# Down projection with seven block products instead of eight, in a two-stage quantized feed-forward kernel

## The diff under test

The rows of a chunk (two halves of 128), a pair of 128-deep slices of the inner dimension and the two halves of 512 output columns make a 2x2 by 2x2 block product. The change computes it by Strassen's seven products. For each of the 16 slice pairs of a chunk, GpSimd forms the five sums and differences of quantized activations (three instructions, bf16) behind the rounding, and TensorE does seven matmuls of 128x128x512 instead of eight: in a first pass three into banks 4, 5 and 6, over all 16 pairs; then VectorE and ScalarE combine the banks; then two passes of two matmuls on top of what stands in banks 4 and 5. The output quarters are added to the residual in six VectorE instructions per chunk, beside two for the combination and one ScalarE copy (four instructions before).

The seven forms of the weights (fp8) are made once, in the first stage's second chunk, by VectorE, ScalarE and GpSimd, written to DRAM, and from then on streamed from there: 57344 bytes per partition and chunk, in 16 blocks through four buffers of 4096 bytes, each refilled when its block's matmuls are done. That frees 16 KB per partition, and the h ring grows from 28 to 36 slots. The plan of steps is new: quantization in steps 2 to 9, block k of chunk c-1 in step k+4, blocks 12 to 15 in steps 0 to 3 of the chunk after; for the first chunk of the first stage all of it later (blocks 0 to 7 in steps 12 to 15, 8 to 15 in steps 0 to 3). The transposes of the quantized input move from bank 6 to bank 7, and the loads of the attention weights move in GpSimd's program order behind the forms of the first 15 chunks.

```diff
-RING = 28
+RING = 36
...
+    q_usual = [0, 0, 2, 2, 2, 2, 2, 2, 2, 2, 0, 0, 0, 0, 0, 0]
+    q_late = [0, 0, 0, 0, 0, 0, 0, 0, 0, 2, 3, 4, 4, 3, 0, 0]
...
+            step = {"blocks": [], "quant": [], "form": [], "comb": None, "pre": None, "mid": None, "fin": None}
             if c > 0:
-                n = min(q_at[p], NP - quantized)
-                step["quant"] = list(range(quantized, quantized + n))
-                quantized += n
-            if p == 1 and old is not None:
-                step["old"], old = old, None
-            for t2 in evac:
-                if t2 == 1 and c < NC:
-                    old = (c - 1, 1)
-                else:
-                    step["evac"].append(t2)
+                step["form"] = list(range(formed, done))
+                formed = done
+                done += (q_late if late else q_usual)[p]
+                step["quant"] = list(range(formed, done))
+            if late_first and c == 1:
+                if p >= 12:
+                    step["blocks"] = [(0, 2 * (p - 12)), (0, 2 * (p - 12) + 1)]
+            elif late_first and c == 2 and p < 4:
+                step["blocks"] = [(0, 8 + 2 * p), (0, 9 + 2 * p)]
+            elif p < 4 and c >= 2:
+                step["blocks"] = [(c - 2, 12 + p)]
+            elif p >= 4 and c >= 1:
+                step["blocks"] = [(c - 1, p - 4)]
+            if late_first and c == 2 and p < 4:
+                step[("comb", "pre", "mid", "none")[p]] = 0
+            if c >= 2 and p == 0 and not (late_first and c == 2):
+                step["mid"] = c - 2
+            if c >= 2 and p == 4:
+                step["fin"] = c - 2
+            if c >= 1 and p in (12, 13) and not late:
+                step["comb" if p == 12 else "pre"] = c - 1
...
+def block_prs(b):
+    if b < 8:
+        return 1, range(2 * b, 2 * b + 2)
+    return (2, range(4 * b - 32, 4 * b - 28)) if b < 12 else (3, range(4 * b - 48, 4 * b - 44))
+PASS_AT = {1: (0, 1536), 2: (24576, 1024), 3: (40960, 1024)}
+def block_span(b):
+    ps_, prs = block_prs(b)
+    o, w = PASS_AT[ps_]
+    return o + prs[0] * w, w * len(prs)
...
-        def down(f, c, t2, pr):
-            sl = ring(f, c, pr)
-            if pr == 0:
-                if t2 == 1:
-                    T.wait_ge(v_evac, (f, c, 0, 1))
-                elif c > 0:
-                    T.wait_ge(v_evac, (f, c - 1, 1, 1))
+        def down(f, c, b):
+            n = c * NP + b
+            W = WDF[n % 4]
+            one, prs = block_prs(b)
+            T.wait_ge(d_wdf[n % 4], (f, n))
+            if b == 0:
+                if c > 0:
+                    T.wait_ge(v_evac, (f, c - 1, "22"))
                 elif f == 1:
                     T.wait_ge(s_k2, NA * 8 - 1)
                     T.wait_ge(v_out, (NA - 1, 7))
-            T.wait_ge(s_round, (f, c, pr))
-            if c == 0 and t2 == 0:
-                if f == 0:
-                    tern_done(T, 2, pr)
+                bank6((f, c, "p"), v_comb)
+            if b == 8:
+                T.wait_ge(s_sx, (f, c))
+                T.wait_ge(v_comb, (f, c, "u"))
+            if b == 12:
+                T.wait_ge(v_evac, (f, c, "21"))
+            for pr in prs:
+                h = hf[ring(f, c, pr)]
+                o = (pr - prs[0]) * (1536 if one == 1 else 1024)
+                if one == 1:
+                    T.wait_ge(g_form, (f, c, pr))
+                    terms = ((5, h[:, 640:768], 0), (4, h[:, 512:640], 512), (6, h[:, 768:896], 1024))
+                elif one == 2:
+                    terms = ((4, h[:, 0:128], 512), (5, h[:, 384:512], 0))
                 else:
-                    T.wait_ge(d_rw[6], 0)
-            for i2 in range(2):
-                for hf in range(2):
-                    mm = te.matmul(out=bank(4 + hf), lhsT=hq[sl][:, i2, t2 * 128:(t2 + 1) * 128],
-                                   rhs=WD[:, 2 * pr + i2, hf * 512:(hf + 1) * 512],
-                                   start=(pr == 0 and i2 == 0), stop=(pr == NP - 1 and i2 == 1))
-            T.then_inc(mm, t_down, (f, c, t2, pr))
+                    terms = ((4, h[:, 128:256], 512), (5, h[:, 256:384], 0))
+                for bk, a, w in terms:
+                    mm = te.matmul(out=bank(bk), lhsT=a, rhs=W[:, o + w:o + w + 512],
+                                   start=(one == 1 and pr == 0),
+                                   stop=(pr == NP - 1), skip_group_check=(one > 1))
+            T.then_inc(mm, t_down, (f, c, b))
...
+    def sync_block(f, n):
+        if n >= NC * NP:
+            return
+        c, b = divmod(n, NP)
+        if n >= 4:
+            Y.wait_ge(t_down, (f,) + divmod(n - 4, NP))
+        elif f == 0:
+            for i in range(4):
+                for k in range(3):
+                    Y.wait_ge(d_f[i][k], dn_made[12 + i])
+        o, w = block_span(b)
+        Y.then_inc(sy.dma_start(out=WDF[n % 4][:, 0:w], in_=wdf_hbm.ap()[:, o:o + w]), d_wdf[n % 4], (f, n))
+    def sync_blocks(f, c, p):
+        for cc, b in plans[f][c, p]["blocks"]:
+            sync_block(f, cc * NP + b + 4)
...
+        def tile(j):
+            s = slots[dn_from[j]]
+            V.wait_ge(d_slot[dn_from[j]], loaded(2, j))
+            V.wait_ge(v_small, ("thr", 2))
+            small(ve.tensor_scalar(out=s[:, 0:D].bitcast(I32), in0=s[:, 0:D], scalar1=rsc[2], scalar2=None,
+                                   op0=ALU.mult), ("int", j))
+            V.wait_ge(v_small, ("int", j))
+            under_gone(V, 2, j)
+            V.then_inc(ve.tensor_scalar(out=fcols(j, 1, 5), in0=two(s[:, 0:D].bitcast(I32)), scalar1=-1.0, scalar2=1.0,
+                                        op0=ALU.max, op1=ALU.min, saturate=False), v_tern, (2, "tile", 2 * j))
+            tern(2, (2, "tile", 2 * j + 1), None, s[:, D:2 * D], True, j)
+        def forms43(j):
+            tern_done(V, 2, j)
+            V.then_inc(ve.tensor_tensor(out=fcols(j, 4, 1), in0=fcols(j, 0, 6), in1=fcols(j, 1, 1), op=ALU.subtract,
+                                         saturate=False),
+                       v_g, j)
...
-        def evac(f, c, t2):
-            for hf in range(2):
-                V.wait_ge(t_down, (f, c, t2, NP - 1))
-                V.wait_ge(v_small, ("cd", f, c))
+        def comb(f, c):
+            V.wait_ge(t_down, (f, c, 7))
+            V.wait_ge(s_sx, (f, c))
+            V.then_inc(ve.tensor_tensor(out=sX[:, :], in0=bank(5), in1=sX[:, :], op=ALU.add), v_comb, (f, c, "u"))
+            V.wait_ge(v_comb, (f, c, "u"))
+            V.then_inc(ve.tensor_tensor(out=pT[:, :], in0=bank(6), in1=sX[:, :], op=ALU.subtract),
+                       v_comb, (f, c, "p"))
+        def pre(f, c):
+            V.wait_ge(v_small, ("cd", f, c))
+            V.wait_ge(v_comb, (f, c, "p"))
+            for t2 in range(2):
                 V.wait_ge(d_xr[t2], (f, c))
-                V.then_inc(ve.scalar_tensor_tensor(out=xr[t2][:, hf * 512:(hf + 1) * 512], in0=bank(4 + hf),
-                                                   scalar=cdv[c % 2][:, t2:t2 + 1],
-                                                   in1=xr[t2][:, hf * 512:(hf + 1) * 512],
-                                                   op0=ALU.mult, op1=ALU.add), v_evac, (f, c, t2, hf))
+                q = xr[t2][:, t2 * 512:(t2 + 1) * 512]
+                V.then_inc(ve.scalar_tensor_tensor(out=q, in0=pT[:, :], scalar=cdv[c % 2][:, t2:t2 + 1], in1=q,
+                                                   op0=ALU.mult, op1=ALU.add), v_evac, (f, c, ("p1", "p2")[t2]))
+        def quarter(f, c, t2, hf_, key):
+            q = xr[t2][:, hf_ * 512:(hf_ + 1) * 512]
+            V.then_inc(ve.scalar_tensor_tensor(out=q, in0=bank(4 if hf_ else 5), scalar=cdv[c % 2][:, t2:t2 + 1],
+                                               in1=q, op0=ALU.mult, op1=ALU.add), v_evac, (f, c, key))
+        def mid(f, c):
+            V.wait_ge(t_down, (f, c, 11))
+            quarter(f, c, 0, 1, "12")
+            quarter(f, c, 1, 0, "21")
+        def fin(f, c):
+            V.wait_ge(t_down, (f, c, 15))
+            V.wait_ge(v_evac, (f, c, "21"))
+            quarter(f, c, 0, 0, "11")
+            quarter(f, c, 1, 1, "22")
             if f == 0:
-                V.wait_ge(v_evac, (f, c, t2, 1))
-                V.run(ve.bn_stats(out=yst[t2][:, 0:6], in_=xr[t2][:, 0:512]))
-                small(ve.bn_stats(out=yst[t2][:, 6:12], in_=xr[t2][:, 512:1024]), ("ystat", c, t2, 1))
-                V.wait_ge(v_small, ("ystat", c, t2, 1))
-                small(ve.bn_aggr(out=ymv[:, t2, :], in_=yst[t2]), ("yag", c, t2))
-                if t2 == 1:
-                    V.wait_ge(v_small, ("yag", c, 1))
-                    newton(("yn", c), ymv[:, :, 1], yve, yyy, ytt, (0, 1, 2))
-                    V.wait_ge(v_small, (("yn", c), "y", 2))
-                    V.run(ve.tensor_copy(out=rs_tab[:, 2 * c:2 * c + 2], in_=yyy))
-                    small(ve.scalar_tensor_tensor(out=nm_tab[:, 2 * c:2 * c + 2], in0=ymv[:, :, 0], scalar=-1.0,
```

(98 more changed lines are left out.)

313 lines of the change are left out of this document (146 added, 167 removed).

## The computation

```python
def _weight_quant(w):
    scale = 1.0 / jnp.clip(jnp.mean(jnp.abs(w)), 1e-05)
    wq = jnp.clip(jnp.round(w * scale), -1.0, 1.0) / scale
    return w + jax.lax.stop_gradient(wq - w)
def _act_quant(x):
    scale = 127.0 / jnp.clip(jnp.max(jnp.abs(x), axis=-1, keepdims=True), 1e-05)
    xq = jnp.clip(jnp.round(x * scale), -128.0, 127.0) / scale
    return x + jax.lax.stop_gradient(xq - x)
def _bitlinear(x, w):
    return jnp.einsum('bsi,oi->bso', _act_quant(x), _weight_quant(w))
gate = jax.nn.silu(_bitlinear(x, w_gate))      # the feed-forward block, 1024 -> 4096
up = _bitlinear(x, w_up)
return _bitlinear(gate * up, w_down)           # 4096 -> 1024
...
# the attention block
K = jnp.exp(_linear(x, Wk1, bk1))
S = jnp.cumsum(K * V, axis=1) / K_cum
Q = jax.nn.sigmoid(_linear(x, Wq1, bq1))
O_ar = S * Q
K2 = _ma_k_activation(_linear(qk2_in, Wk2, bk2))
S2 = jnp.cumsum(K2 * E, axis=1)
return _linear(O_ar + O_ma, Wproj, bproj)
...
x = L0_attn_x                                   # 8 x 4096 x 1024, float32
x = x + 0.5 * _L0_ffn_ref(_layernorm(x, axis=-1), L0_ffn_w_gate, L0_ffn_w_up, L0_ffn_w_down)
x = x + _L0_attn_ref(_layernorm(x, axis=-1), ...)
x = x + 0.5 * _L0_ffn_ref(_layernorm(x, axis=-1), L0_ffn_w_gate, L0_ffn_w_up, L0_ffn_w_down)
```

## The kernel as it stood

| quantity | value |
|---|---|
| time, median of 3 runs | 3716.08 us (3714.01 to 3717.12) |
| the profiled execution | 3714.19 us, span 3713.2 us |
| spans of the 8 cores | 3698.3 to 3713.2 us |
| TensorE busy | 3298.5 us (89%) |
| VectorE busy | 2512.2 us (68%) |
| ScalarE busy | 1819.2 us (49%) |
| GpSimd busy | 256.7 us (7%) |
| DMA | 253.50 MB, mean 68 GB/s |
| chain that ended last | PE 75%, DVE 10%, ACT 6% |
| down matmuls (L707) | 4096, 954.8 us busy |
| gate and up matmuls (L670, L685) | 8192 each, 998.4 and 985.6 us busy |

### One profiled run, no edit

How to read it: one execution, slowest core, us unless ns; L and a number is a source line. 1 busy time by engine, 2 the same in 40 slices (tenths; PEclk the granted TensorE clock), 3 DMA queues, 4 the chain that set the end, 5 groups by cost and what they waited for, 6 DMA issues and landing times.

```text
span 3713.2 us, 60865 instructions; the slowest of 8 cores (3698.3 to 3713.2 us)
## 1 busy us (share of the span) xinstructions
PE 3298.5 (89%) x23558; PEld 2302.6 (62%) x23558; DVE 2512.2 (68%) x4639; ACT 1819.2 (49%) x2492; POOL 256.7 (7%) x466
## 2 busy tenths in 40 slices
PE   0066899999999999987898895999999999999998
PEld 0055577777777777763344342777777777777775
DVE  1476677666666667756999996666666666666664
ACT  3667444444444444446888874344444444444442
POOL 0000000000000000002444442000000000000000
PEclk9988999999999999998999997999999999999999
DMA  6665311111101011134222213410111111101000
GB/s 204 215 193 170 137 35 35 35 35 39 43 35 41 35 35 39 44 77 87 97 80 80 104 70 120 133 35 35 35 35 39 42 35 41 35 35 52 35 24 35
DMA packets 82188, 253.50 MB, mean 68 GB/s; under 512 B 9201, under 2 KB 13297, under 8 KB 81394
## 3 DMA queue, kind: packets, MB, share of 16 engines
q1 hardware_dynamic: 77746, 241.22, 19.0%
q0 software_dynamic: 4160, 8.39, 1.5%
HBM read 195.05 MB, written 62.91 MB: 69 GB/s over the span
## 4 chain that ended last, share of the span: by engine, by line
PE 75%; DVE 10%; ACT 6%; issue 4%; DMA 3%; SPq 2%; DVEq 0%; POOL 0%; ACTq 0%; POOLq 0%
PE ps L707 24%; PE ps L685 21%; PE ps L670 21%; PE ps L772 5%; PE ps L792 2%; SPq L396 1%; PE ps L751 1%; PE ps L650 1%; ACT absscr L1274 1%; DVE hring L996 1%; DVE xr L1046 1%; DVE kk L1177 1%; DMA xrb<-x1s 1%; ACT stg L1274 1%; DVE stg L868 1%
## 5 line engine op out<-in xcount | busy, mean ns | idle before, releaser
L670 PE MATMUL ps<-aq,wg 128*128 128x256 bf16 x8192 | 998.4, 276 | 53.7 <-DVE pp L968 42.8
L685 PE MATMUL ps<-aq,wu 128*128 128x256 bf16 x8192 | 985.6, 274 | 18.8 <-DVE hring L996 13.1
L707 PE MATMUL ps<-wd,hring 128*128 128x512 fp8e4 x4096 | 954.8, 381 | 22.6 <-ACT hring L1346 10.7
L670 PEld LDWEIGHTS ps<-aq,wg 128*128 128x128 fp8e4 x8192 | 807.6, 99 | 225.7 <-issue 62.4
L685 PEld LDWEIGHTS ps<-aq,wu 128*128 128x128 fp8e4 x8192 | 803.9, 98 | 122.4 <-issue 25.7
L968 DVE TENSOR_TENSOR pp<-ps,cgb 128x512 f32<-128x512 f32 x512 | 352.5, 688 | 611.3 <-PE ps L670 608.8
L1342 ACT ACTIVATE pp<-pp 128x512 f32<-128x512 f32 x512 | 321.8, 629 | 899.0 <-DVE pp L968 896.1
L707 PEld LDWEIGHTS ps<-wd,hring 128*128 128x128 bf16 x4096 | 400.5, 98 | 426.7 <-issue 31.4
L996 DVE TENSOR_TENSOR hring<-ps,pp 128x512 f32<-128x512 f32 x512 | 352.7, 689 | 176.8 <-PE ps L685 132.7
L1350 ACT ACTIVATE pp<-hring 128x512 f32<-128x512 f32 x512 | 322.5, 630 | 297.3 <-DVE hring L996 297.3
L1346 ACT CAST hring<-tq 128x512 bf16<-128x512 int32 x512 | 311.8, 618 | 161.5 <-DVE tq L1037 161.5
(11 more groups left out here) (137 smaller groups left out, 2712.8 us busy)
## 6 DMA issues: line engine op xcount, KB each, us to landing
stg<-wut SPq DMA_DIRECT2D x20, 1024.0 KB, 8.2
xp<-x SPq DMA_DIRECT2D x32, 512.0 KB, 3.3
stg<-wgt SPq DMA_DIRECT2D x16, 1024.0 KB, 19.0
stg<-wdt SPq DMA_DIRECT2D x16, 1024.0 KB, 16.2
xr<-x SPq DMA_DIRECT2D x32, 512.0 KB, 3.8
x1s<-xr SPq DMA_DIRECT2D x32, 512.0 KB, 2.9
xt<-x1s SPq DMA_DIRECT2D x32, 512.0 KB, 5.9
xrb<-x1s SPq DMA_DIRECT2D x32, 512.0 KB, 3.9
```

The lines of the kernel that those rows point to most:

```text
L670: mm = te.matmul(out=ps[:, k, t2 * CT:(t2 + 1) * CT], lhsT=WG[:, ic, i0:i0 + 128], rhs=aq[c % 2][:, ic, :], start=(ic == 0), stop=(ic == 7))
L685: mm = te.matmul(out=ps[:, 2 + k, t2 * CT:(t2 + 1) * CT], lhsT=WU[:, ic, i0:i0 + 128], rhs=aq[c % 2][:, ic, :], start=(ic == 0), stop=(ic ...
L707: mm = te.matmul(out=bank(4 + hf), lhsT=hq[sl][:, i2, t2 * 128:(t2 + 1) * 128], rhs=WD[:, 2 * pr + i2, hf * 512:(hf + 1) * 512], start=(pr ...
```

## Forecast, written ahead of the run

TensorE was taken to set the pace in the steady part of both feed-forward stages, so removed matmuls shorten chunks fully. Sum: 3716 - 111 + 15 + 30 + 10 = 3660 us, 8 in 10 within 3603 to 3718.

## On the chip

Run time went up by 1.4%.

The changed kernel takes 3767.53 us (3766.09 to 3768.0), the kernel before 3716.08 us: a ratio of 1.0139 with a 95% interval of 1.0119 to 1.0159, so it is slower by 1.4%. The prediction was 3660 us. The profiled execution's span is 3765.9 us on core 5. Some executions had a lower granted clock on a part of the cores (one of the four of the kernel before, 3843.68 us, is left out of its median here), so the experiments are read by stretches of the trace beside their times.

What follows compares the result with a forecast made beforehand.

Steps and rivals of the forecast that it cites:

- stalls in the steady chunks: Both feed-forward stages: GpSimd's forms, 2 us each, two per 5.0 us step, mostly hidden; 0.5 us a chunk, 15 us.
- the tails: End of each stage: nothing hides 16 forms of 2 us, 32 us, replacing 64 matmuls of 16.05 us; +15 us each, 30.
- the start-up: First chunks: seven weight forms on top of VectorE's work, half the first chunk's down work put off; +10 us.
- VectorE's busy share as slack: Steady stages: VectorE busy only 70% and 68%, so four more passes of 0.74 us per chunk are hidden on average.
- The rival that I named: GpSimd and VectorE delay each other, forms exceed 4 us, each of 32 chunks waits 5 us: 3770 us; slower overall 0.14.
- "No wait" for the streamed weights: Weight streaming adds 235 MB, about 75 GB/s to 36; the start-up already moves 193, so no wait.

## Looking back

### Why the change made the kernel slower, and why the prediction of a gain was wrong

The matmuls were saved as the prediction had it: eight take 1.73 us before and after, and where nothing else interferes a chunk is 3.46 us shorter (85.07 to 81.61 us, with two down blocks put around the transposes). Over 32 chunks that is 111 us. The kernel took 3767.5 us instead of 3716, so 162 us came back, where the prediction had 55 (15 for stalls in the steady chunks, 30 for the tails, 10 for the start-up).

**The main cause: GpSimd's passes over the activations**, which form the sums and differences that the seven products need. With them left out, and as many matmuls of the same size, the kernel took 3708.05 us: 59.5 us less, and with the kernel before within 0.4% (ratio 0.9981, 0.996 to 1.0001). That is the whole of the 51.5 us by which the changed kernel is slower. 3.58 us in each steady chunk of the first stage are VectorE being held up, since the steady chunk stayed at 86.6 us when the passes ran with nobody waiting for them in it, and went to 83.07 without them. In the second tail they stand bare: 1.63 us a form, sixteen in a row, and the tail is 51.7 us without them, 67.3 with them. From one form to the next in the chain there, in the changed kernel:

```profile
3739.54 0.62 POOL hring L1594
...
3740.51 0.67 POOL hring L1599
3741.18 0.62 POOL hring L1594
```

**The premise that failed first: VectorE's busy share as slack.** The prediction read VectorE's 70% and 68% in the two steady stretches as room for four more passes and for whatever GpSimd did beside it, called the forms mostly hidden, and took 0.5 us of stalls a chunk, 15 us in all. Measured, this term is 3.58 us in each of 13 chunks of the first stage, 46.5 us. VectorE's quantizations lie in steps 2 to 9 of 16, and there a two-operand instruction in SBUF runs beside GpSimd's, at 0.80 us instead of 0.685, and a step of the square root on a 128x2 operand at 0.30 instead of 0.16; VectorE is busy 6.0 us a chunk more than without the forms. The price was 3.58 us in the first stage's steady chunks and none in the second's, where the same slowdown (0.774 us there) stayed hidden.

It took two things together. The prediction saw that the evacuations, the statistics of the output and the square root now meet in step 4 of the first stage, and gave them no price of their own. They put VectorE 5.0 us behind there (10.26 us from the gate product of step 3 to that of step 4, where the second stage has 5.22), with and without GpSimd's passes. Without the passes VectorE makes this up in the steps behind, and the chunk is 83.07 us; with the passes but without the statistics, in the second stage, it is 83.07 us too; with both it is 86.65.

The rival that I named, engines holding each other up, was right in kind; its condition (forms of over 4 us) was wrong, since a form takes 1.95 us and the loss is VectorE's. That its 3770 us lie beside the measured 3767.5 is luck: it has 5 us in each of 32 chunks, which with its own tails and start-up sums to 3805 us, and the runs show 3.58 us in the first stage alone.

**A term that the sum did not have: the cover of the transposes.** Before, two groups of down matmuls ran between the transposes of the next chunk's input and its first gate matmul. The new plan has its block ahead of the transposes, and nothing behind them, and TensorE waits for ScalarE's copy 31 times, 46.1 us in all (before 4 times, 10.9 us). With one block of down matmuls moved a step later and the next one put behind the transposes, all else kept, the kernel took 3729.89 us (ratio to before 1.0034, against 1.0139): 37.6 us less. The prediction's rows do not show it, but the trace before does, with eight down matmuls between the transposes and the gate matmuls, and so does the diff. A run with this order and without the forms was not made, so that the 59.5 and the 37.6 us add up is not shown.

**The start-up: +10 predicted, +34.3 in one chunk.** The second chunk of the first stage took 174.7 us instead of 140.4 on core 5 (medians of the eight cores: 172.1 and 141.8). With GpSimd's two passes over the weights cut to two columns it took 159.4, and VectorE's busy time fell from 137.4 to 111.3 us. The other 19 us have the size of VectorE's own passes over the forms (16 of 1.22 us, 18.8 us by the profile), and its busy time is still 15.7 us above that of before; that these passes are the cause, and not the wait for the forms' stores to free their buffers, was not tested by a run. That the loop through the four form buffers set the pace was tested, by making the difference forms ahead of the rounding: the chunk took 179.6 us, longer and not shorter. That speaks against the loop but does not rule it out, since the same edit made VectorE's scaling of the weights 1.54 us instead of 0.94. TensorE, half idle there, was granted 0.73 of its full clock over the chunk, against 0.85 before, between its levels of 1.2 and 2.4 GHz. The chunk behind it grew by 7.1 us against before: beside its own share it has four blocks more than a later chunk, of the first chunk's put-off down work (32 matmuls, 6.9 us).

**"No wait" for the streamed weights: right in the steady part, wrong in the first tail.** The prediction had the stream at about 75 GB/s on top of 36; the steady part moves 129 and 123 GB/s, so it is nearer 90, and still no steady chunk waits for it. A block of 512 KB lands 3.7 us after its issue (median over the span). In the first tail the attention weights are loaded at the same time; a block then takes 11.5 us, and the DMA engines, nearly always busy by the profile, set the pace. With those loads held back until the last down block, the tail, to the start of the last down matmul, was 67.5 us instead of 81.0 (50.3 before), but attention, which then waits for its weights, made more than that up (735.0 us instead of 705.1 to the second stage's first gate product). Without the activation forms but with the loads, the tail was 83.3. Each bound hides the other: with the loads away, TensorE waits for forms (14.8 us in 14 waits). The Trainium skill says this of transfers in "DMA: Bandwidth & Descriptors", section "Issuing engines are not separate DMA queues": they all run on the same 16 engines and interleave, whoever started them. The trace agrees: the attention weights are GpSimd's loads and the blocks SyncE's, and a block takes 11.5 us with those loads in flight and 4.2 us without them.

**The tails: +30 predicted, 54 measured.** 27.1 + 20.3 us, and twice the 3.46 us that the missing matmuls should have taken off. The forms' part was about right (+15 a tail; 15.6 us measured in the second). The rest is the loads above, and work that moved in: the last four blocks of each chunk now lie in the chunk behind it, so those of chunk 14 (32 matmuls, 6.9 us) run in a tail, and the second stage's first two chunks are 13.5 us shorter for it and for other shifts.

Moving the output's statistics from step 4 to step 10 lengthened the first stage's chunk from 86.65 to 88.70 us, because they then stood ahead of an operand that TensorE waits for (38.0 us in 10 chunks). How much of the 3.58 us a better place for them would win back stays open.

### What to carry to other kernels

An engine's busy share over a stage is not slack, and two burdens that each hide alone (here a bunch of work in one step, and passes slowed in the steps behind it) need not hide together: look at the steps in which its work has to be done, at what a second engine running beside it does to its durations, and at its place in program order ahead of the engine that sets the pace. When a plan of steps is rewritten, list what each old block of work covered (here the copy of the transposes, 1.5 us at each chunk's boundary) and see that something still covers it. A stream that is free in the steady part has to be checked again where the stages meet and other bulk loads run.

### What the runs showed of the hardware that I had not expected

VectorE is held up by GpSimd by operand, not in general. Steady part of the first stage, before, after, and without the forms: 0.685, 0.798, 0.683 us for the quantization (two operands in SBUF); 0.684, 0.716, 0.681 for the maximum (the same); 0.688, 0.686, 0.687 for the product with one operand in PSUM; 1.210, 1.203, 1.206 for the reduction of one operand. Tiny instructions lose most for their size: the steps of the square root on 128x2 operands took 0.16 us before and 0.30 on average after, and the conversions of such an operand, with one input, 0.17 and 0.35 to 0.38. Beside the long passes over the weights (1.40 and 2.51 us each) the quantization took 1.39 us on average, and 1.02 with those passes cut; the scaling of a 128x1024 f32 tile, one operand in SBUF, took 0.94 us, and 1.54 where it was put beside them.

The Trainium skill has the rule in "SBUF — State Buffer", section "Who interferes with whom": the two engines share one pair of SBUF ports under an exclusive lock, and a VectorE instruction contends when it has two SBUF inputs against a GpSimd instruction that reads SBUF, or when it runs in a 2-port mode. The rows above agree, the reduction and the PSUM operand included; for the instructions with one SBUF input that were held up, no run here shows in which mode they ran.

GpSimd's own passes in the second tail, from the trace's timeline: 0.66 us for 128x256 bf16 and 0.42 us for 128x128, three to a form every 1.63 us.
